# A token mixer worked in pairs of batch elements, on the two halves of TensorE's array

## Time and profile before

| | |
|---|---|
| time, median of 3 | 4452.66 us (4449.1 to 4455.22) |
| profiled execution | 4455.51 us, span 4453.8 us |
| the mixer's first TensorE work, last Wo product | 17.96 us, 235.18 us |
| granted TensorE clock, 100 to 120 us, 140 to 160 us | 0.99, 0.50 |
| TensorE busy in those two stretches of 20 us | 20.00 us, 19.10 us |
| VectorE busy in them | 6.12 us, 4.37 us |
| GpSimd busy, 80 to 100, 100 to 120, 120 to 140 us | 18.34 us, 3.96 us, 0.00 us |

### The profile page before, as it was taken

How to read it: one execution, slowest core, us unless ns; L and a number is a source line. 1 busy time by engine, 2 the same in 40 slices (tenths; PEclk the granted TensorE clock), 3 DMA queues, 4 the chain that set the end, 5 groups by cost and what they waited for, 6 DMA issues and landing times. The chain is left out here.

```text
span 4453.8 us, 181421 instructions
## 1 busy us (share of the span) xinstructions
PE 2995.3 (67%) x66333; PEld 2469.7 (55%) x66335; DVE 2944.2 (66%) x21838; ACT 2038.3 (46%) x13497; POOL 311.6 (7%) x662
## 2 busy tenths in 40 slices
PE   7969999999999999994444444444444443284476
PEld 3348888888888888884333333333333333184222
DVE  1268888888888888885555555555555556221387
ACT  1057777777777777773333333333333331011143
POOL 5000000000000000000000000000000000534200
PEclk8755555555555555555555555555555555555586
DMA  2020000000000000002000000000000000032000
GB/s 71 0 82 0 0 0 0 0 0 0 0 0 0 0 0 0 0 0 39 0 0 0 0 0 0 0 0 0 0 0 0 0 0 1 20 86 47 10 0 12
DMA packets 77975, 41.25 MB, mean 9 GB/s; under 512 B 64928, under 2 KB 72160, under 8 KB 76896
## 3 DMA queue, kind: packets, MB, share of 16 engines
q1 hardware_dynamic: 55361, 31.38, 2.6%
q10 hardware_dynamic: 17952, 4.46, 0.4%
q0 software_dynamic: 4608, 4.73, 0.4%
HBM read 23.60 MB, written 16.95 MB: 9 GB/s over the span
## 5 line engine op out<-in xcount | busy, mean ns | idle before, releaser
L477 PE MATMUL z_f_dec<-out_sub_dec,U 128*128 128x4 f16 x3303 | 266.1, 173 | 932.2 <-DVE out_sub_dec L538 932.1
L477 PEld LDWEIGHTS z_f_dec<-out_sub_dec,U 128*128 128x128 bf16 (+1 forms) x3303 | 175.1, 109 | 1033.8 <-DVE out_sub_dec L538 1033.8
L497 ACT ACTIVATE forget_dec<-z_f_dec 128x4 f32<-128x4 f32 x1101 | 191.0, 174 | 770.0 <-PE z_f_dec L477 770.0
L477 PE MATMUL z_ig_bwd<-out_sub_bwd,U 128*128 128x4 f16 x9909 | 530.1, 166 | 0.0
L477 PE MATMUL z_ig_fwd<-out_sub_fwd,U 128*128 128x4 f16 x9909 | 511.1, 166 | 2.0 <-issue 2.0
L513 DVE SCALAR_TENSOR_TENSOR cell_add_dec<-forget_dec,c_half_dec 128x4 f32<-128x4 f32 x1101 | 182.2, 165 | 467.5 <-ACT forget_dec L497 467.5
L477 PEld LDWEIGHTS z_ig_bwd<-out_sub_bwd,U 128*128 128x128 bf16 (+1 forms) x9909 | 457.7, 105 | 0.0
L477 PEld LDWEIGHTS z_ig_fwd<-out_sub_fwd,U 128*128 128x128 bf16 (+1 forms) x9909 | 442.7, 104 | 2.1 <-issue 2.1
L477 PE MATMUL z_ig_dec<-out_sub_dec,U 128*128 128x4 f16 x6606 | 360.7, 166 | 0.0
L508 ACT ACTIVATE out_by_fwd<-cell_fwd 128x4 f32<-128x4 f32 x1101 | 229.1, 208 | 220.7 <-DVE cell_fwd L519 220.7
L477 PE MATMUL z_ig_fwd<-out_rest_fwd,U 128*128 128x4 f16 x3303 | 329.6, 166 | 0.0
(11 more groups left out here) (363 smaller groups left out, 10670.6 us busy)
## 6 DMA issues: line engine op xcount, KB each, us to landing
raw<-slots SPq DMA_DIRECT2D x68, 128.0 KB, 2.3
slots<-zeros SPq DMA_DIRECT2D x8, 1024.0 KB, 10.1
answers<-res ACTq DMA_DIRECT2D x34, 128.0 KB, 2.1
gamma<-in_L_tok_d_gamma_batched SPq DMA_DIRECT2D x8, 512.0 KB, 7.9
expert_w<-in_L_ffn_W SPq DMA_DIRECT2D x1, 2048.0 KB
slots<-XN,slot POOLq DMA_INDIRECT x72, 2.1
got<-answers,slot POOLq DMA_INDIRECT x72, 2.4
out_h<-R SPq DMA_DIRECT2D x4, 256.0 KB
```

Of the source, the lines that this page charges most:

```text
L477: return pe.matmul(out, U[part][:, g * H:(g + 1) * H], h, start=False, stop=last, skip_group_check=True)
L497: act.activation(self.forget[:, :], self.z_of(k, 1), ACT.Tanh, scale=1.0 / Z_SCALE)\
```

```diff
-        x = sb("x_rows", [P, B, IMG_TILES, D])
-        xT = sb("x_cols", [D, 2, T_IMG])
+        PAIRED = B // 2
+        PHASES = PAIRED * HALVES
+        PER = IMG_TILES // HALVES
+        RING = 3
+        x = sb("x_rows", [P, IMG_TILES, B, D])
+        xT = sb("x_cols", [P, PAIRED, T_IMG])
+        scaled = sb("scaled", [P, 2, 2, BANK])
+        blocks = sb("tok_blocks", [P, len(names), P])
+        w = {n: blocks[:, i, :] for i, n in enumerate(names)}
...
+            for n in names:
+                for h in range(2):
+                    half = slice(h * D, (h + 1) * D)
+                    sp.dma_start(w[n][half, half], a["L0_tok_" + n]).then_inc(loaded_w, 16)
...
-                        last = pe.matmul(ps_ret[:, h, :], v[:, b % 2, s, :], scaled[:, s % 2, h * BANK:(h + 1) * BANK],
-                                         start=(s == 0), stop=(s == IMG_TILES - 1))
...
-                            last = pe.matmul(ps[:, h, :], kT[:, b % 2, s * P:(s + 1) * P],
-                                             qT[:, b % 2, h * BANK:(h + 1) * BANK], start=True, stop=True)
...
+            def scores(g, s):
+                p, h = divmod(g, HALVES)
...
+                ps = start(f"score{g}.{s}")
+                for b in range(2):
+                    part = slice(b * D, (b + 1) * D)
+                    last = pe.matmul(ps[:, b, :], kT[part, p, s * P:(s + 1) * P], qT[part, p, h * BANK:(h + 1) * BANK],
+                                     start=True, stop=True)
+                last.then_inc(filled, 1)
+
+            def apply(g, s):
...
+                for b in range(2):
+                    last = pe.matmul(ps_ret[b * D:(b + 1) * D, h, :], v[:, p, s, b, :], scaled[:, s % 2, b, :],
+                                     start=(s == 0), stop=(s == IMG_TILES - 1), skip_group_check=True)
+                last.then_inc(applied, 1)
...
+            for g in range(PHASES):
                 for s in range(IMG_TILES):
+                    scores(g, s)
+                    if g == 0 and s < PER:
+                        turn_gamma(PER + s)
                     if s:
+                        apply(g, s - 1)
+                    elif g:
+                        apply(g - 1, IMG_TILES - 1)
+                    if g and s == 1:
+                        answer(g - 1)
+                    if g == FIRST and s == 3:
+                        columns(1)
+                    if g == FIRST and s == 5:
+                        project(1)
...
+                dve.tensor_tensor(scaled[:, s % 2, :, :], place(name)[:, :, :],
+                                  gammaT[:, s:s + 1, h * BANK:(h + 1) * BANK].to_broadcast([P, 2, BANK]), ALU.mult)\
+                   .then_inc(emptied_of(name), 1)
```

More of the change, by code:

```diff
@@ L101, in sem @@
             return ctx.enter_context(nc.semaphore(name))
+        PAIRED = B // 2
         HALVES = T_IMG // BANK
-        R, ident, ones_row = c["R"], c["ident"], c["ones_row"]
+        PHASES = PAIRED * HALVES
+        PER = IMG_TILES // HALVES
+        RING = 3
+        R, ident = c["R"], c["ident"]
         gamma = sb("gamma", [P, IMG_TILES, T_IMG])
         gammaT = sb("gammaT", [P, IMG_TILES, T_IMG])
-        x = sb("x_rows", [P, B, IMG_TILES, D])
-        xT = sb("x_cols", [D, 2, T_IMG])
@@ new lines, in token_mixer @@
+        qT = sb("qT", [P, PAIRED, T_IMG])
+        kT = sb("kT", [P, PAIRED, T_IMG])
+        v = sb("v_rows", [P, PAIRED, IMG_TILES, 2, D])
+        scaled = sb("scaled", [P, 2, 2, BANK])
+        retT = sb("retT", [P, HALVES, BANK])
+        y = sb("y_rows", [P, PER, 2, D])
+        neg = sb("y_neg", [P, PER, 2, D])
+        names = ("Wq", "Wk", "Wv", "Wo")
+        blocks = sb("tok_blocks", [P, len(names), P])
+        w = {n: blocks[:, i, :] for i, n in enumerate(names)}
+        bq, bk = sb("tok_bq", [P, 1]), sb("tok_bk", [P, 1])
@@ L118, in token_mixer @@
         bv, bo = sb("tok_bv", [P, D]), sb("tok_bo", [P, D])
         slope = sb("tok_slope", [P, 1])
[L120 to L124, removed]
@@ L125, in token_mixer @@
-        pair = (ps_a, ps_b)
-        loaded_x, loaded_w = sem("loaded_x"), sem("loaded_w")
+        ring = [ctx.enter_context(nc.psum_tensor(f"tok_ring{i}", [P, 2, BANK], F32)) for i in range(RING)]
+        ps_ret = ctx.enter_context(nc.psum_tensor("tok_ret", [P, HALVES, BANK], F32))
+        blank, loaded_w = sem("tok_blank"), sem("loaded_w")
+        loaded_x = [sem(f"loaded_x{i}") for i in range(PAIRED)]
         loaded_g = [sem(f"loaded_g{k}") for k in range(IMG_TILES)]
         filled = sem("filled")
-        emptied = sem("emptied")
@@ L131, in token_mixer @@
[L131 to L134, removed]
-        c["cells"].semaphores(ctx)
[L139 to L146, removed]
+        emptied = [sem(f"emptied{i}") for i in range(RING)]
@@ new lines, in token_mixer @@
+        applied, ret_copied, y_done = sem("applied"), sem("ret_copied"), sem("y_done")
+        c["cells"].semaphores(ctx)
+        FIRST = HALVES - 1
+        order = ["cols0", "q0", "k0", "v0"] + [f"gamma{k}" for k in range(PER)]
+        for g in range(PHASES):
+            for s in range(IMG_TILES):
+                order.append(f"score{g}.{s}")
+                if g == 0 and s < PER:
+                    order.append(f"gamma{PER + s}")
+                if g and s == 1:
+                    order.append(f"y{g - 1}")
+                if g == FIRST and s == 3:
+                    order.append("cols1")
+                if g == FIRST and s == 5:
+                    order += ["q1", "k1", "v1"]
@@ new lines, in token_mixer, with place, flat, emptied_of @@
+        order.append(f"y{PHASES - 1}")
+        turn = {name: n for n, name in enumerate(order)}
+        def place(name):
+            return ring[turn[name] % RING]
+        def flat(name):
+            return place(name)[:, :, :].rearrange("p h n -> p (h n)")
+        def emptied_of(name):
+            return emptied[turn[name] % RING]
+        def wait_filled(eng, name):
+            eng.wait_ge(filled, turn[name] + 1)
+        def wait_emptied(eng, name):
+            eng.wait_ge(emptied_of(name), turn[name] // RING + 1)
@@ L151, in _, with rows @@
         def _(sp):
[L152 to L157, removed]
+            def rows(p):
+                for b in (2 * p, 2 * p + 1):
+                    sp.dma_start(x[:, :, b, :], a["x"][b, 0, :, :].rearrange("(k p) d -> p k d", p=P))\
+                      .then_inc(loaded_x[p], 16)
+            rows(0)
+            sp.wait_ge(blank, 1)
+            for n in names:
+                for h in range(2):
+                    half = slice(h * D, (h + 1) * D)
+                    sp.dma_start(w[n][half, half], a["L0_tok_" + n]).then_inc(loaded_w, 16)
+            for h in range(2):
+                half = slice(h * D, (h + 1) * D)
+                sp.dma_start(bq[half, :], a["L0_tok_bq"].rearrange("(d o) -> d o", o=1)).then_inc(loaded_w, 16)
+                sp.dma_start(bk[half, :], a["L0_tok_bk"].rearrange("(d o) -> d o", o=1)).then_inc(loaded_w, 16)
             sp.dma_start(bv[:, :], a["L0_tok_bv"].partition_broadcast(P)).then_inc(loaded_w, 16)
@@ L164, in _ @@
                 sp.dma_start(gamma[:, k, :], g[:, k, :]).then_inc(loaded_g[k], 16)
+            rows(1)
             c["cells"].load(sp)
-            sp.wait_ge(loaded_w, 16 * 10)
+            sp.wait_ge(loaded_w, 16 * 16)
         @block.gpsimd
@@ L173, in _ @@
         def _(pe):
[L174 to L177, removed]
-            def turn_gamma(k):
[L180 to L184, removed]
-                pe.wait_ge(loaded_g[k], 16)
-                fill(gamma_turn(k), gammas)
@@ L188, in project_tokens @@
[L188 to L206, removed]
-                                     start=True, stop=True, skip_group_check=True)
-                last.then_inc(v_filled, 1)
@@ L210, in _ @@
[L210 to L213, removed]
-                turn_gamma(k)
[L215 to L225, removed]
-                        last = pe.matmul(ps_ret[:, h, :], v[:, b % 2, s, :], scaled[:, s % 2, h * BANK:(h + 1) * BANK],
-                                         start=(s == 0), stop=(s == IMG_TILES - 1))
-                    last.then_inc(applied, 1)
-                    return last
-                for s in range(IMG_TILES):
-                    def scores(ps):
-                        for h in range(HALVES):
-                            last = pe.matmul(ps[:, h, :], kT[:, b % 2, s * P:(s + 1) * P],
-                                             qT[:, b % 2, h * BANK:(h + 1) * BANK], start=True, stop=True)
-                        return last
-                    fill(turn(b, SCORES + s), scores)
-                    if s:
[L239 to L247, removed]
@@ new lines, in start, with columns @@
+            def start(name):
+                n = turn[name]
+                if n >= RING:
+                    pe.wait_ge(emptied[n % RING], n // RING)
+                return ring[n % RING]
+            def columns(p):
+                pe.wait_ge(loaded_x[p], 32)
```

(172 more changed lines are left out.)

## The result

The kernel takes 4340.33 us median (4336.69 to 4343.54, four runs) against 4453.94 us for the kernel before (4449.1 to 4459.58, four runs): a ratio of 0.9746, 95% interval 0.9733 to 0.976, 113.6 us less. The profiled execution took 4339.1 us, its span 4337.3 us.

What follows compares the result with a forecast made beforehand. TensorE was taken to bound the mixer: first scores 43 us, 32 steps of 2.9, second pair 9, Wo 5 and tail 5 make 155 us against 240, a gain of 85 us, so 4368 us, between 4340 and 4400.

Steps and rivals of the forecast that it cites:

- the case of full overlap: In the mixer: a step of about 2.1 us, mixer ending at 129 us, kernel 4342 us; no chance of its own given.
- What bounds the stage: In the mixer: TensorE bounds it, VectorE needs 1.2 us a step and waits for scores; nothing behind the mixer changes.
- The step that failed: Mixer steps: second element's first record runs only beside first element's second, three record times for four, about 2.9 us.
- the predicted 155 us: End of the mixer: 43 + 32 x 2.9 + 9 + 5 + 5 = 155 us against 240, a gain of 85 us.
- The first scores: Start of the mixer's steps: the first scores stand at about 43 us.
- The second pair, Wo and the tail: In the mixer: 9 us for the second pair's work between steps, 5 us for Wo, 5 us of tail.
- The clock: TensorE in the mixer: two of three 17 us gaps go, idle time falls, so most steps at the full clock.
- The strongest way to slower: Mixer: no overlap and half clock, about 7.1 us a step, mixer end near 295 us, kernel about 4508; slower had 0.03.

## Why the prediction was right in direction, and too small

The prediction was 4368 us, 85 us less than before, with a range of 4340 to 4400 us. Measured: 4340.33 against 4453.94 us, 113.6 us less, at the fast end of that range. The main cause has two parts of like size. The halves of the array work at the same time: with that taken away alone the kernel took 4378.92 us, 38.6 us more. And the whole array is in use, by 128x128 operands or by two halves at once, which went with TensorE's clock at its upper level nearly throughout and with shorter steps: the kernel before with its operands filled up with zeros, and the same work and waits, took 4405.46 us, 46.6 us less than before. By the start of the layer norm, which came 117.1 us earlier, the filled array gave 47.0 us, the pairs with their shared work and earlier start 28.0 us, the order 4.3 us and the overlap 37.9 us. The result lies 0.3 us inside the range, whose fast end stood near the case of full overlap; that it did not fall outside is luck.

- **What bounds the stage: right.** It was said that TensorE bounds the mixer, that VectorE's 1.2 us a step doesn't, and that nothing behind the mixer changes. VectorE's product still takes 1.224 us in a step of 2.07 us, and from the layer norm's start to the end the spans are 4214.1 and 4214.7 us.
- **The step that failed: how far two halves overlap.** The prediction let the second element's first record run only beside the first element's second, three record times for four, and so a step of 2.9 us. Measured: 2.07 us. Two of the four records start at 43.55 us together, and the four end 0.43 us after the first two, as they would with each half running its own pair; with the overlap taken away alone a step took 3.43 us. This is 32 x 0.83 = 26.6 us of the 32.4 us by which the mixer ended ahead of the predicted 155 us. The case of full overlap (2.1 us a step) had been priced at 4342 us and not taken as the likeliest. Its mechanism is the one that came; that its time is within 2 us of the result is in part luck, since its mixer was to end at 129 us and ended at 122.6 us. The Trainium skill, "TensorEngine Tiling (Array Packing)", under Key Properties of its tiling modes, says that tiles run independently and in parallel, weight loads and matmuls alike; the trace agrees, for float32 too.
- **The first scores: too late by 13 us.** They were left at 43 us. They start at 30.12 us. The first transposes run at 8.47 us while the weights still land, so that the projections start at 18.88 us and not at 22.33 us (3.5 us); the projections, full-clock lengths after about 5 us, take 7.7 us and not 10.6 us (3.0 us); and four gamma transposes stand ahead of the scores and not eight (6.4 us). The four late gammas give back 4 x 1.03 = 4.1 us inside the steps.
- **The second pair, Wo and the tail: right.** 9 us was set for the second pair and 5 us each for Wo and the tail; the pair's transposes took 1.0, its projections 5.4 us, and one wait for the keys 1.6 us, 8.0 us together. What had no term were 4.5 us in which values waited for VectorE, and 1.7 us of one step at the half clock. Put together: 30.1 + 4.1 + 32 x 2.07 + 8.0 + 3.3 (three Wo products) + 4.5 + 1.7 + 4.5 (tail) = 122.4 us, against 122.60 measured and 155 predicted.
- **The clock: right level, not the whole reason.** The prediction expected the full clock because idle time falls. The granted clock did stay at 1.00 to 100 us and was 0.91 from 100 to 120 us, where it fell behind the wait of 2.23 us. But less idle time was not needed for most of that. With the old order and so the gaps between phases put back alone the kernel took 4345.97 us, 5.6 us more than the change, and the clock stayed at 1.00 over idle times of 0.70 and 1.11 us. With every old wait kept and only the operands filled up to the whole array, q, k and v of the second element took 1.98, 1.88 and 1.90 us, and of three gaps only one brought the clock down, until its first projection was through. In the kernel before the same three took 3.67, 3.62 and 3.67 us in every element, 10.7 us without a break in TensorE. These are half-clock lengths: the granted clock was 0.50 beside them in the last three elements, and the Wo product, which has v's shape, took 2.00 us at 1.00. (In the first element the profile's row still reads 1.00 beside the same lengths, so there the lengths decide.) The steps behind them lost a further 19.7 us (35.1, 39.2 and 35.1 us from an element's first scores to its last values against 29.9 us in the first element). With only q, k, v and Wo filled up, the kernel took 4428.46 us: the projections recovered, some steps still dropped. So in these runs the clock went with how much of the array was in use, together with the waits, and not with the waits alone. Whether half-array operands without any gap would have kept it up as well is not shown: no run took the gaps out of the kernel before. The Trainium skill, "TensorE: Matmul & The Clock Gate", Part 1, has the gate follow how busy TensorE has been lately; by the profile's busy time TensorE was as busy on 64x64 operands as on 128x128 ones, with another clock, and the measurement decides.
- **The strongest way to slower: did not come.** It took no overlap and the half clock throughout, 7.1 us a step. The overlap came, and one step of 32 showed the half clock. (By the prediction's own sum, 43 + 32 x 7.1 + 19, its mixer would end at 289 us, not 295.)

What stays open: how the filled array's 47.0 us split between clock and step length. Eight steps at the full clock went from 29.9 to 27.7 us with scores and values both on the whole array, 4 x 2.2 = 8.8 us. The other 38 us (19.7 us in the steps, 14.7 us in the three gaps, 3.7 us ahead of the first scores) lie where the kernel before has records of half-clock length; they are put down to the clock from these lengths, not from a run that changed the clock alone.

## What to carry to other kernels

Before a chain of small matmuls is repacked, compare the durations of one shape early and late and look at the granted clock beside them: where 64x64 matmuls run at double length for 11 us without a break, filling the array up, even with zeros, is a cheap first step, here 47 us of mixer. Two matmuls on separate halves of the array then take 0.6 of the time that they take one after the other (2.07 us a step against 3.43 us), also where float32 makes two records of each. With the array filled, closing three gaps was worth only 4 us; what it is worth with half-array operands was not measured.

## What the runs showed of the hardware that was not expected

- **Zeros in the operands paid.** The same count of matmuls and columns, with 64 rows or columns of zeros added, made the kernel 46.6 us faster (4405.46 against 4452.02 us), for the most part because the records kept their full-clock length.
- **Changing the tile's shape has a price.** Alternating scores on 64x128 and values on 128x64 took 3.77 us a step at the full clock in the kernel before, and whole-array scores and values of the same columns 3.43 us, 1.72 us each: 0.17 us per change of shape. With both halves at work the two took 1.06 and 1.01 us, where half of 1.72 is 0.86 us, the same 0.15 to 0.2 us above. The Trainium skill, "TensorEngine Tiling (Array Packing)", Key Properties, says that a change of mode drains TensorE; the numbers agree. No run changed only the alternation, but two places in the traces have the same product twice in a row, and there the spacing is short: the last two value products of an element in the kernel before start 1.72 us apart (3.65 us for both, 1.93 us for one alone), and two steps' scores in the changed kernel with the old order put back start 0.86 us apart (1.99 us for both, 1.13 us for one step's). So it is the change of shape that costs, and not the half array. The two rows, of the kernel before and of that run:

```profile
69.20 3.65 PE L226 MATMUL tok_ret<-scaled,v_rows 128*64 128x512 f32 x8
```

```profile
53.25 1.99 PE L245 MATMUL tok_ring<-qT,kT 64*128 64x512 f32 x8
```

- **VectorE's last two instructions of a phase varied with what GpSimd did.** In the changed kernel they took 2.00 us together at 104.43 us, beside GpSimd's last preparations, and TensorE's values waited 2.2 us behind them; they took 0.76 us at 121.29 us, when GpSimd was done, but also at 58.61 us, when GpSimd ran instructions of one or two columns. So it is not enough that GpSimd is at work. That was seen in the trace and not tested apart.
